# Projections and score maxima of a head layer in one block, interleaved, without whole-array matmuls ahead of the first slot

### What is the reference?

```python
x = x + attn(layernorm(x))                       # one head, 2048 keys
x = x + xattn(layernorm(x), ctx)                 # 16 heads of 16, 1601 keys: softmax(q k / 4) v, then Wo
h = layernorm(x)
a = softmax(q(h) k(h) / 4) v(h) @ Wo + bo        # 16 heads of 16, 2048 keys
y = h + layernorm(a, g1, be1)
p = softmax(y @ Wg + bg); top 2 of 8 experts
out = x + y + layernorm(sum(p_e * (y @ We_e + b_e)), g2, be2)
```

### What was edited?

Each head layer is one block. A plan gives the order for TensorE; VectorE, ScalarE, GpSimd and the DMA queue derive theirs from it. The projections use banks 0 to 3 (before, eight), the units keep 4, 5 and 7. Only the rows of the first eight heads (m = 0) of K and Q are made before or early among the units; the others (`second`) stand among later units. Keys are loaded chunk by chunk for group 0, and the units are reordered so that the first 16 need the first quarter of keys only. The high part is one bitwise AND instead of two operations. The statistics of the cross layer move into the first attention, the last tile's apart. The four whole-array matmuls are gone.

```diff
-WARM = 4
+TOP = -4096
+NPRT = 3
@@ first attention, vector engine
+                for t in range(NT):
+                    tile(t, t % 2, t == NT - 1)
+                    if t:
+                        next_normalize(t - 1)
+                    if t < NT - 1:
+                        next_statistics(t)
@@ the plan of a head layer
             def unit_of(n):
                 n %= UNITS
-                return n % 2, n // 32, n // 8 % 4, n // 2 % 4
+                return n % 2, n // 8 % 2, n // 2 % 4, n // 16
+            def weave(often, seldom):
+                out, given = [], 0
+                for i, e in enumerate(often):
+                    while given * len(often) < i * len(seldom):
+                        out.append(seldom[given])
+                        given += 1
+                    out.append(e)
+                return out + seldom[given:]
+            unit = [("unit", n, 0) for n in range(AHEAD)]
+            v_late = [("V", v, 0) for v in range(v_units)]
+            second = [("K", n, 1) for n in range(NCH)] + [("Q", n, 1) for n in range(NCH)]
+            rows_of = lambda what, n: [(what, n, c) for c in range(DC)]
+            products_of = lambda n: [("O", 2 * n, 0), ("O", 2 * n + 1, 0)]
             if cross:
+                plan = rows_of("T", 0) + [("Q", 0, 0)] + [("K", n, 0) for n in range(NCH)] + v_late[:3]
+                late = []
+                for n in range(1, NCH):
+                    late += rows_of("T", n) + [("Q", n, 0)] + v_late[2 * n + 1:2 * n + 3]
+                late += second
+                plan += weave(unit[:UNITS], late)
             else:
+                plan = rows_of("C", 0) + products_of(0) + rows_of("C", 1) + products_of(1) + rows_of("C", 2)
+                plan += rows_of("T", 0) + [("K", 0, 0), ("Q", 0, 0)]
+                plan += products_of(2) + rows_of("C", 3) + rows_of("T", 1) + [("K", 1, 0)] + products_of(3)
+                plan += weave(unit[:16], rows_of("T", 2) + [("K", 2, 0)] + rows_of("T", 3) + [("K", 3, 0)])
+                plan += weave(unit[16:UNITS], [("Q", n, 0) for n in range(1, NCH)] + v_late + second)
+            plan += unit[UNITS:UNITS + 8] + [("turn", 0, 0)]
+            plan += unit[UNITS + 8:]
+            def bank_of(e):
+                return PS[:, prep.index(e) % 4, :]
@@ lists of the other engines
+            def take(e):
+                j = split.index(e)
+                dve_plan.append(("top", j, 0))
+                pool_plan.append(("rest", j, 0))
+                sp_plan.append(("store", j, 0))
+                if j and split[j - 1][2] == 0:
+                    sp_plan.append(("load", j - 1, 0))
+            for e in plan:
+                what, n, _ = e
+                for w in waiting:
+                    w[1] -= 1 if what == "unit" else 4
+                while waiting and waiting[0][1] <= 0:
+                    take(waiting.pop(0)[0])
...
+                elif what in "KQ":
+                    waiting.append([e, 4])
@@ DMA queue
+                    for what, j, _ in sp_plan:
+                        if what == "store":
+                            store(j)
+                        elif what == "load":
+                            load(j)
+                            if j == max(i for i, e in enumerate(split) if e[2] == 0):
+                                sp.wait_ge(ka1_s, 1)
+                                for n in range(len(aq)):
+                                    load_a(0, n)
+                        else:
+                            minus_max(j)
@@ vector engine
+                    def top(j):
+                        size = kch[split[j][1]][1] if split[j][0] == "K" else CH
+                        dve.wait_ge(*emptied(split[j]))
+                        if j >= NPRT:
+                            dve.wait_ge(st_s[j % NPRT], 16 * (j // NPRT))
+                        dve.tensor_scalar(PRT[:, j % NPRT, 0, 0:size].bitcast(I32), F[:, j % 2, 0:size].bitcast(I32),
+                                          TOP, None, ALU.bitwise_and).then_inc(p2_s, 1)
@@ tensor engine
+                    for e in plan:
+                        what, n, _ = e
+                        if what in "CTOKQV":
+                            p = prep.index(e)
+                            if p >= 4:
+                                pe.wait_ge(*emptied(prep[p - 4]))
...
+                        else:
+                            entry("prologue", prologue.index((what, n)), what, n, 0, 0)
                     pe.wait_ge(one_s, 1)
-                    for r, (what, n) in enumerate(prologue):
-                        if r % 4 == 0 and r // 4 < v_units - v_mid - v_end:
-                            k = v_end + r // 4
-                            pe.wait_ge(v_s, k - 3)
-                            v_products(pe, v_mid + k, PS[:, k % 4, :]).then_inc(vmm_s, 1)
-                        entry("prologue", r, what, n, 0, 0)
-                    full_array(WARM)
                     group(0, "first")
```

More of the change, by code:

```diff
@@ L215, in _ @@
                 q_emptied(NCH - 1)
[L216 to L219, removed]
+                for t in range(NT - 1):
+                    if t + 2 < NT:
+                        q_tile(t + 2, t % 2, False)
+                    pool.wait_ge(sems["mv2"], t + 1)
+                    pool.tensor_scalar(vareps[:, t:t + 1], mv[:, t, 1:2], EPS, None, ALU.add).then_inc(sems["var2"], 1)
+                    pool.wait_ge(sems["var2"], t + 1)
+                    pool.tensor_tensor(rstd[:, t:t + 1], vareps[:, t:t + 1], mhalf[:, t:t + 1],
+                                       ALU.pow).then_inc(sems["rstd2"], 1)
             @block.vector
@@ L468, in heads_layer @@
             kch = [(n * CH, min(CH, keys - n * CH)) for n in range(-(-keys // CH))]
[L471 to L557, removed]
@@ new lines, in heads_layer, with key_chunks @@
+            plan += unit[UNITS:UNITS + 8] + [("turn", 0, 0)]
+            plan += unit[UNITS + 8:]
+            prep = [e for e in plan if e[0] in "CTOKQV"]
+            split = [e for e in prep if e[0] in "KQ"]
+            prologue = [(what, n) for what, n, _ in plan if what in ("unit", "turn")]
+            assert sorted(set(prep)) == sorted(prep)
+            def bank_of(e):
+                return PS[:, prep.index(e) % 4, :]
+            def key_chunks(k):
+                return range(quarters[k] // CH, (quarters[k] + quarter - 1) // CH + 1)
@@ new lines, in heads_layer @@
+            (pe_s, act_s, dve_s, stat_s, mv_s, var_s, rstd_s, h_s, p2_s, p3_s, one_s, ka1_s) = (
+                sname(n) for n in ("pe", "act", "dve", "stat", "mv", "var", "rstd", "h", "p2", "p3", "one", "ka_one"))
+            st_s = [sname(f"st{i}") for i in range(NPRT)]
+            aq = [(0, KT // 2), (KT // 2, KT)]
+            ka_in = [sname(f"ka{i}") for i in range(len(aq))]
+            kc_in = [sname(f"kc{i}") for i in range(len(kch))]
+            kb_in = sname("kb")
+            q_in = [sname(f"q{i}") for i in range(NCH)]
@@ new lines, in emptied, with stored, heads_of @@
+            def emptied(e):
+                by_dve = e[0] == "O"
+                same = sum(1 for w in prep[:prep.index(e) + 1] if (w[0] == "O") == by_dve)
+                return (dve_s if by_dve else act_s), same
+            def stored(sp, j):
+                sp.wait_ge(st_s[j % NPRT], 16 * (j // NPRT + 1))
+            def heads_of(scr, part, g, half):
+                first = (g * HG + half * NPAIR) * DH
+                return scr[part, first:first + NPAIR * DH, :].rearrange("(h d) t -> d h t", h=NPAIR)
@@ new lines, in load_k, with load_q @@
+            def load_k(sp, g, to, lo, hi, loaded):
+                for b in range(LOADS):
+                    half, b = divmod(b, len(K_PARTS))
+                    at = half * HALF + b * DH
+                    sp.dma_start(to[at:at + DH, :, lo:hi],
+                                 heads_of(kscr, K_PARTS[b], g, half)[:, :, lo:hi]).then_inc(loaded, 16)
+            def load_q(sp, g, c):
+                for b in range(LOADS):
+                    half, b = divmod(b, len(Q_PARTS))
+                    at = half * HALF + b * DH
+                    sp.dma_start(Q[at:at + DH, c],
+                                 heads_of(qscr, Q_PARTS[b], g, half)[:, :, c * CH:(c + 1) * CH]
+                                 ).then_inc(q_in[c], 16)
@@ L753, in heads_layer @@
             zero_s = sname("zero")
-            vmm_s, v_s = sname("vmm"), sname("v")
+            dve_plan, pool_plan, sp_plan, waiting = [], [], [], []
+            def take(e):
[11 more added lines that the diff above has]
+                    take(waiting.pop(0)[0])
+                if what == "unit":
+                    dve_plan.append(e)
+                    if n == UNITS - 1:
+                        pool_plan.append(("minus", 0, 0))
+                elif what == "turn":
+                    sp_plan.append(("rows", 0, 0))
+                elif what in "KQ":
+                    waiting.append([e, 4])
+                elif what == "O":
```

(234 more changed lines are left out.)

200 lines of the change are left out of this document (20 added, 180 removed).

### What does the profiler show before the change?

One profiled execution on the slowest core, in us unless ns is written; L12 is line 12 of the kernel. 1 busy time (PEld: TensorE's weight loads), 2 busy tenths in 40 slices (PEclk: granted clock), 3 DMA queues, 4 the chain that ended last, 5 costly groups with the idle time before them and its releaser, 6 DMA issues. The chain is left out here.

```text
span 1931.9 us, 32966 instructions
## 1 busy us (share of the span) xinstructions
PE 1858.3 (96%) x13588; PEld 904.2 (47%) x13588; DVE 1486.8 (77%) x2786; ACT 1091.5 (56%) x1230; POOL 193.8 (10%) x360
## 2 busy tenths in 40 slices
PE   7999999899999999999996999999999999999898
PEld 3666665444444444444363433333333333335353
DVE  3322225789999999999186899999999999943777
ACT  2122222137777777777831288878788878885111
POOL 1000004400000000000044000000000000001511
PEclk9999999779999999999997699999999999999899
DMA  4000001602012012110028030123023011001000
GB/s 151 1 1 0 0 0 67 172 1 44 10 35 44 22 23 44 22 23 2 2 99 173 1 42 10 26 34 43 10 42 43 10 26 27 1 2 44 1 17 28
DMA packets 36991, 64.90 MB, mean 34 GB/s; under 512 B 8425, under 2 KB 17905, under 8 KB 35953
## 3 DMA queue, kind: packets, MB, share of 16 engines
q1 hardware_dynamic: 36848, 62.90, 15.4%
HBM read 44.39 MB, written 17.96 MB: 32 GB/s over the span
## 5 line engine op out<-in xcount | busy, mean ns | idle before, releaser
L934 DVE TENSOR_REDUCE arena_h<-PS 128x1 f32<-128x402 f32 (+1 forms) x2048 | 1154.1, 628 | 61.2 <-PE PS L1027 49.7
L991 ACT ACTIVATE arena_h<-PS 128x1024 f32<-128x1024 f32 (+1 forms) x928 | 927.3, 1025 | 271.0 <-PE PS L1058 270.9
L1080 PE MATMUL PS<-arena_h 128*32 128x256 f32 (+1 forms) x7424 | 590.2, 391 | 9.2 <-ACT arena_h L982 6.3
L1058 PE MATMUL PS<-Q,KA 50*128 50x512 f32 (+1 forms) x1856 | 540.9, 442 | 2.9 <-ACT arena_h L991 2.6
L1027 PE MATMUL PS<-KB,Q 48*128 48x402 f32 (+1 forms) x1024 | 369.1, 471 | 11.5 <-DMA Q<-c_q_parts 6.8
L1027 PE MATMUL PS<-KA,Q 48*128 48x402 f32 (+1 forms) x1024 | 340.1, 425 | 0.0
L1058 PEld LDWEIGHTS PS<-Q,KA 50*128 50x128 f32 (+1 forms) x1856 | 237.1, 183 | 141.8 <-issue 124.6
L1080 PEld LDWEIGHTS PS<-arena_h 128*32 128x32 f32 (+1 forms) x7424 | 148.6, 108 | 286.0 <-issue 191.6
L1027 PEld LDWEIGHTS PS<-KB,Q 48*128 48x128 f32 x1024 | 170.9, 199 | 172.6 <-DVE arena_h L934 121.3
L1027 PEld LDWEIGHTS PS<-KA,Q 48*128 48x128 f32 x1024 | 152.7, 184 | 142.6 <-DVE arena_h L934 93.5
L378 PE MATMUL PS<-arena_a 128*128 128x512 f32 x256 | 120.0, 593 | 0.0
(11 more groups left out here) (136 smaller groups left out, 1075.2 us busy)
## 6 DMA issues: line engine op xcount, KB each, us to landing
Q<-c_q_parts SPq DMA_DIRECT2D x96, 64.0 KB, 2.7
KB<-s_k_parts SPq DMA_DIRECT2D x24, 256.0 KB, 8.7
Q<-s_q_parts SPq DMA_DIRECT2D x96, 64.0 KB, 5.4
KA<-s_k_parts SPq DMA_DIRECT2D x48, 128.0 KB, 4.9
KB<-c_k_parts SPq DMA_DIRECT2D x24, 200.1 KB, 6.8
c_q_parts<-arena_h SPq DMA_DIRECT2D x8, 512.0 KB, 6.3
s_k_parts<-arena_h SPq DMA_DIRECT2D x8, 512.0 KB, 2.8
s_q_parts<-arena_h SPq DMA_DIRECT2D x8, 512.0 KB, 8.7
```

The source lines that it names most:

```text
L934: dve.tensor_reduce(mxs[:, slot, row, k:k + 1], bank[:, 0:quarter], AX.X, ALU.max).then_inc(md_s, 1)
L991: act.activation(PX[0:rows, i % 2, 2 * pair:2 * pair + 2, :], PS[0:rows, 2 * pair:2 * pair + 2, :], ACT.Exp, scale=DH ** -0.5).then_inc(ex ...
L1058: mm = pe.matmul(PS[0:rows, 2 * pair + half, :], KA[r, pair, kt * P:kt * P + rows].bitcast(F32R), Q[r, c, pair, :].bitcast(F32R), start=Tr ...
L1080: mm = pe.matmul(PS[32 * h:32 * h + 32, 6, at], VG[0:rows, kt, h, :], PX[0:rows, i % 2, 2 * (h % NPAIR) + h // NPAIR, at], start=(kt == 0 ...
```

### How fast was the old version?

| | before |
|---|---|
| median of 3 runs | 1933.03 us (1932.47 to 1935.59) |
| profiled execution, its own time | 1933.72 us |
| its span | 1931.9 us |
| TensorE busy | 1858.3 us (96%) |
| VectorE busy | 1486.8 us (77%) |
| ScalarE busy | 1091.5 us (56%) |
| GpSimd busy | 193.8 us (10%) |
| projections of cross, first matmul | 310.65 us |
| first slot of cross | 412.00 us |
| transposes of self, first | 964.78 us |
| first slot of self | 1098.64 us |

### What was predicted before the run?

VectorE was taken to bound the maxima in both preparations; moving 64 of 84 units among projections would save about 17 and 23 us, less 2 us per layer for the clock, giving 1896 us, range 1872 to 1921.

### What happened to the run time?

New time over old: 1.0095, so slower.

The changed kernel took 1948.48, 1954.54, 1996.39 and 2002.72 us (median 1975.47); the kernel before ran between 1931.34 and 1935.59 us. It is slower: the ratio is 1.0095 (95% interval 1.0062 to 1.0128), and 1.02 by the medians. The ratio leaves out the two slow runs, more than 1.5% above the fastest of the same kernel, whose mean granted clock was lower too (0.93 against 0.95 to 0.96), which may understate the loss, so full ranges are given as well.

What follows compares the result with a forecast made beforehand.

Steps and rivals of the forecast that it cites:

- 40 forecast: Preparations ahead of the first slots: savings of about 17 us in cross and 23 us in self.
- Inside a slot stretch the clock fell and was back within 4 us, so 2 us per layer.: Last 20 units into first slots: clock falls but recovers soon, as at 936 to 940 us; 2 us charged per layer.
- The low clock as the way to the other side: Slots: clock staying 0.50 without whole-array matmuls could cost 25 us more per layer, ending near 1945 us; slower had chance 0.07.
- The units go under the projections: Both preparations: 64 of 84 units run among remaining projections, leaving 81 to 85 us in cross and 111 in self.
- TensorE idle for 15.55 us in self until queries and keys come back.: Self preparation before the change: after projecting, TensorE waits 15.55 us for queries and keys to be stored and return from HBM.
- Waits on stores behind loads on the one queue: Self preparation: some 5 us for stores queued behind loads, counted within its 111 us.
- The statistics moved into the first attention find VectorE idle.: First attention: VectorE has idle time for the moved statistics; no separate cost was given.

### Why was the prediction wrong?

Forecast was 1896 us, faster, with 1872 to 1921 as the range; measured was a kernel slower than before, 1948 to 2003 us against 1933. The main cause is the removal of the four whole-array matmuls (128 rows, results unused) that stood ahead of the first attention slot of each head layer. The slots of both layers then began at a granted clock of 0.50 and kept it for about 65 and 24 us in the profiled run, which made the two slot stretches 24.7 and 9.5 us longer. With only these matmuls put back the kernel took 1925.56 us (1921.5 to 1927.9), and with only these matmuls taken out of the kernel before it went from about 1934 to between 1963 and 2140 us.

The profiled run of the changed kernel (1954.54 us) lies about 58 us above the forecast. Some 30 of these are the clock in the slots (34 lost against 4 charged). Another 26 are in the preparations: 14 us gained against 40 forecast. Without the loss in the slots the kernel would have ended near 1920 us (an estimate, 1954.5 less 34), so the clock decided the sign.

Point by point:

- *"Inside a slot stretch the clock fell and was back within 4 us, so 2 us per layer."* This is the step that failed. It generalised from one event. At 936 us of the kernel before, the clock returned within 4 us, but there VectorE was idle: no units (matmuls on 48 rows for the score maxima) stood among the slots, only scores on 50 rows and products on up to 128. At the start of the slots the units are there, and the clock stayed low for 24 us to about 411 us with TensorE busy throughout, in the six profiled openings without matmuls ahead of them (both layers of three kernels). That the units made the difference between the two places is a reading; it was not tried by itself. The kernel before also held a warning. In its maxima TensorE was busy and the clock at 0.50 for 40 us, and it came up only in the whole-array matmuls, which start at 406.40 (the length comes first; TensorE and VectorE are the first and third of the busy times, and the granted clock is the third number from the end):

```profile
366.00:406.40 40.40, 39.79 (x84) 22.89 (x83) 39.99 (x84) 0.27 (x1) 12.39 (x21) 0.50 0.29 66
...
410.00:412.00 2.00, 2.00 (x7) 0.70 (x5) 0.00 (x0) 0.00 (x0) 0.00 (x0) 0.90 0.00 0
```

- *The low clock as the way to the other side.* It was named, with up to 25 us more per layer and 1945 us as the end, and the kernel to be slower got a chance of 0.07. The mechanism was right. The size fits the profiled run in cross (24.7 us) and is too large in self (9.5 us); the slowest run, 2003 us, is far beyond 1945. All three profiled kernels without these matmuls opened the slots of both layers at 0.50.
- *The units go under the projections.* Right. The first unit started 20 us into the cross preparation (forecast 21) and 36 us into that of self (forecast 33). With seven buffers and the matmuls put back, the preparations took 85.3 and 122.0 us, the matmuls of 6.1 and 5.3 us among them. Without those that is 79 and 117 us, together 196, against a forecast of 83 and 111, together 194.
- *TensorE idle for 15.55 us in self until queries and keys come back.* Read too simply. The matmuls that ended this idle time are of values and need neither; the first unit followed 3.7 us later. All engines left the block of preparation together there, after its last stores.
- *Waits on stores behind loads on the one queue: "some 5 us", in self alone.* Mis-sized, and the second step that failed. The low part and high part of keys and queries go to HBM through three buffers, and twelve loads of keys stood in the queue ahead of a store that frees one. VectorE waited 9.8 and 11.0 us, and all maxima behind it with it. Seven buffers took 12.1 and 12.7 us off the two preparations, which is most of the 26 us that they were above the forecast, and 20 us off the kernel's time when the whole-array matmuls were in place (1925.56 to 1905.87 us).
- *The statistics moved into the first attention find VectorE idle.* Right: that stage ended at 310.65 us before and at 310.3 to 311.5 us in the five profiled kernels with the change, 311.43 in the changed kernel.

A note on the clock. The Trainium skill, "TensorE: Matmul & The Clock Gate", section "What's actually happening", says that a gate sets TensorE's clock by how busy it has recently been, and that activity lifts it. The trace agrees that it is one of two levels, and that four whole-array matmuls lift it. It disagrees where busy means what the profile shows: 400 us at 100% busy did not lift it, with matmuls on 48 and 50 rows and products on 32 columns (the kernel before, without its whole-array matmuls). Nor did four matmuls on 48 rows put in place of the whole-array ones (7.2 us): the slots began at 0.50 and the kernel took 1961 to 1989 us. The measurement decides.

So the change held a gain of about 27 us, as the kernel with both repairs shows (1905.87 us). Having only three buffers took 20 us of that gain, and the missing matmuls turned the rest into a loss. A rival account, that the new idle time brought the clock down and so was the root of it all, fell: with seven buffers the idle time behind the stores was gone, and the clock fell all the same among the last units before the first slot; with the matmuls back and the idle time kept, the slots ran at 1.00.

### What carries over to other kernels?

Before removing matmuls whose result nobody uses, look at the granted clock on both sides of them. If it is 0.50 before and 1.00 behind, as here, their price (5 to 6.5 us) may buy the speed of the stage that follows; take them out alone and measure. A stage of matmuls on few rows can run at half clock while the profile calls TensorE 100% busy, here for 411 us, and a wide spread between runs is a symptom. When stores and loads share one queue, count the loads that stand ahead of the store that frees a buffer, add the store's own time to land (6.4 of 9.8 us here), and see whether the engine that waits has buffers enough for that; here seven in place of three removed the wait.

### What did the runs show of the hardware that was not expected?

- The low clock can outlive many 48- and 50-row matmuls. From the first slot on it lasted about 65, 125 and 411 us in cross and 24, 26 and 31 us in self, in the three profiled kernels without matmuls ahead of the slots, at 100% busy.
- It did not end at just any place. All eight returns (two more are in the kernel with the four matmuls on 48 rows) fell into the end of a group of eight products on 128 rows. In cross, the three kernels with the interleaving had it at one and the same place of a chunk, some 3 us ahead of its four 128x128 transposes (at 468.5, 516.4 and 480.8 us). But it had stayed at 0.50 through many such groups before, with seven buffers also through this place one chunk earlier, so what ends it is open.
- Four matmuls on 128 rows (5 to 6.5 us) were followed by a clock of 1.00 at the first slot in both layers of all three profiled kernels that have them; the same on 48 rows (7.2 us) were not.
- In the slots half the clock costs less than half the speed: 1107 records instead of 1884 in 200 us, a rate of 0.59.
